# Attention over edges: one VectorE instruction for both halves in four places, and ScalarE's four exponentials in a row

### What does this kernel compute?

```python
w_m = (efeat @ W_msg + b_msg).reshape(E, in_f, -1)
w_a = (efeat @ W_attn + b_attn).reshape(E, in_f, -1)
h_src = feat[src][:, :, None]
e1 = w_m * h_src
e2 = w_a * h_src
seg_max = jax.ops.segment_max(e2, dst, num_segments=N)
ex = jnp.exp(e2 - seg_max[dst])
denom = jax.ops.segment_sum(ex, dst, num_segments=N)
attn = ex / denom[dst]
ft = jax.ops.segment_sum(e1 * attn, dst, num_segments=N)
return ft.sum(axis=1)
```

### What was edited?

VectorE's penalty add, difference, part product and ratio were one instruction for each half u; each becomes one instruction over both halves, with the penalty row broadcast. The semaphores count accordingly: ScalarE waits once for both halves' differences, and runs the exponentials in the order `ex` of half 0, `ex` of half 1, `p_keep` of half 0, `p_keep` of half 1 (before: `ex` and `p_keep` of half 0, then of half 1). The part product waits for the first two, each half's scans for its own `p_keep`. The elements computed are the same.

```diff
@@ -617,7 +617,7 @@
 
             def sum_inputs(c, i, k):
                 since(pe, rows_in, 2 * c)
-                pe.wait_ge(ratio_in, 2 * c + 2)
+                pe.wait_ge(ratio_in, c + 1)
                 for t in range(C):
                     for u in range(2):
                         mm = nc.tensor.matmul(p_out[:, t, :], ratio[:, u, t * P:(t + 1) * P], sel[:],
@@ -652,10 +652,12 @@
                 since(act, x_done, 2 * c + u - 1)
                 nc.scalar.copy(hb[:, u], p_hb[:]).then_inc(hb_in, 1)
 
-            def exponentials(c, u):
-                act.wait_ge(args_in, 2 * c + u + 1)
-                nc.scalar.activation(ex[:, u], arg[:, u, 1], ACT.Exp).then_inc(exp_done, 1)
-                nc.scalar.activation(p_keep[u][:], arg[:, u, 0], ACT.Exp).then_inc(exp_done, 1)
+            def exponentials(c):
+                act.wait_ge(args_in, c + 1)
+                for u in range(2):
+                    nc.scalar.activation(ex[:, u], arg[:, u, 1], ACT.Exp).then_inc(exp_done, 1)
+                for u in range(2):
+                    nc.scalar.activation(p_keep[u][:], arg[:, u, 0], ACT.Exp).then_inc(exp_done, 1)
 
             def inverse(c, k, u):
 
@@ -684,8 +686,7 @@
                 c, i, k = at(0)
                 if at(1):
                     place_sources(*at(1))
-                exponentials(c, 0)
-                exponentials(c, 1)
+                exponentials(c)
                 if at(1):
                     take_spread(*at(1), 0)
                     take_spread(*at(1), 1)
@@ -703,9 +704,8 @@
 
             def ratios(c, i, k):
                 since(v, out_in, c)
-                for u in range(2):
-                    v.wait_ge(inv_in, 2 * c + u + 1)
-                    tt(ratio[:, u], num[:, u, k], inv[:, u], ALU.mult).then_inc(ratio_in, 1)
+                v.wait_ge(inv_in, 2 * c + 2)
+                tt(ratio[:], num[:, :, k], inv[:], ALU.mult).then_inc(ratio_in, 1)
 
             nc.vector.memset(zeros[:], 0.0).then_inc(zeros_in, 1)
 
@@ -731,23 +731,19 @@
                     v.wait_ge(x_done, 2 * c + u + 1)
                     st.did(scan(now[u][:, 1:W + 1], pen[:, k], mxv[:, u, 1], was[u], ALU.add, ALU.max))
                 st.wait()
-                st.did(tt(mxv[:, 0, 0], now[0][:, 0:W], pen[:, k], ALU.add))
-                tt(mxv[:, 1, 0], now[1][:, 0:W], pen[:, k], ALU.add).then_inc(pen_read, 1)
-                st.wait()
-                tt(arg[:, 0], mxv[:, 0, 0:2], now[0][:, 1:W + 1].rearrange("p (o x) -> p o x", o=1).to_broadcast([P, 2, W]),
-                   ALU.subtract).then_inc(args_in, 1)
+                tt(mxv[:, :, 0], top[:, :, k, 0:W], pen[:, k:k + 1].to_broadcast([P, 2, W]), ALU.add).then_inc(pen_read, 1)
                 v.wait_ge(pen_read, c + 1)
-                tt(arg[:, 1], mxv[:, 1, 0:2], now[1][:, 1:W + 1].rearrange("p (o x) -> p o x", o=1).to_broadcast([P, 2, W]),
+                tt(arg[:], mxv[:, :, 0:2], top[:, :, k, 1:W + 1].rearrange("p u (o x) -> p u o x", o=1).to_broadcast([P, 2, 2, W]),
                    ALU.subtract).then_inc(args_in, 1)
                 if at(-1):
                     ratios(*at(-1))
+                v.wait_ge(exp_done, 4 * c + 2)
+                tt(part[:], mxv[:, :, 2], ex[:], ALU.mult).then_inc(part_in, 1)
                 for u in range(2):
-                    v.wait_ge(exp_done, 4 * c + 2 * u + 1)
-                    tt(part[:, u], mxv[:, u, 2], ex[:, u], ALU.mult).then_inc(part_in, 1)
-                    v.wait_ge(exp_done, 4 * c + 2 * u + 2)
+                    v.wait_ge(exp_done, 4 * c + u + 3)
                     scan(den[:, u, k], p_keep[u][:], ex[:, u], den[:, u, 1 - k, W - 1:W],
                          ALU.mult, ALU.add).then_inc(den_in, 1)
-                    v.wait_ge(part_in, 2 * c + u + 1)
+                    v.wait_ge(part_in, c + 1)
                     st.did(scan(num[:, u, k], p_keep[u][:], part[:, u], num[:, u, 1 - k, W - 1:W], ALU.mult, ALU.add))
                 st.wait()
                 if k == 1:
@@ -1852,7 +1848,7 @@
 
 
 
-STEPS_FT, STEPS_AT, STEPS_MS, STEPS_GF, STEPS_NB, STEPS_NG = 6, 14, 114, 14, 17, 40
+STEPS_FT, STEPS_AT, STEPS_MS, STEPS_GF, STEPS_NB, STEPS_NG = 6, 12, 114, 14, 17, 40
 
 INPUTS = ("x", "src_s", "dst_s", "next_s", "src_b", "dst_ext", "src_rows", "ef_t", "ea_t", "wgt", "w_att", "root_w",
           "edge_w", "w1", "b1", "w2", "b2", "w1b", "w2b", "w3", "b3", "wl1", "bl1", "wl2", "bl2", "wl3", "bl3", "ident", "sel", "before",
```

### What does the profiler show before the change?

The page is one execution under the profiler, slowest core; times in us unless marked ns, Lnnn a source line. Parts: engine busy times, 40 slices in busy tenths (PEclk is TensorE's granted clock), DMA queues, the critical chain, the costliest instruction groups (busy, mean ns, idle before and its releaser), DMA issues. The chain is left out here.

```text
span 6145.5 us, 56550 instructions
## 1 busy us (share of the span) xinstructions
PE 2895.6 (47%) x11892; PEld 1751.6 (29%) x11892; DVE 3960.9 (64%) x7151; ACT 1407.9 (23%) x3210; POOL 4454.5 (72%) x4040
## 2 busy tenths in 40 slices
PE   0777777777761010101037770001322344449998
PEld 0444444444430010101025550000111222224444
DVE  7999998999887555555547765553444222348886
ACT  1444444444430000000000000000111111125555
POOL 0777777777777888888867757776777577678883
PEclk9999999999999999999999999999999999999999
DMA  5222222222222222222210002222222222255552
GB/s 218 70 54 54 54 54 54 54 54 54 54 45 56 36 28 36 28 36 28 28 10 16 17 19 28 31 31 32 36 30 35 29 36 36 35 138 146 165 148 86
DMA packets 443729, 337.73 MB, mean 55 GB/s; under 512 B 291023, under 2 KB 397760, under 8 KB 443038
## 3 DMA queue, kind: packets, MB, share of 16 engines
q0 software_dynamic: 178432, 81.58, 13.1%
q1 hardware_dynamic: 211192, 232.33, 12.0%
q10 hardware_dynamic: 54054, 23.29, 1.3%
HBM read 190.56 MB, written 152.56 MB: 56 GB/s over the span
## 5 line engine op out<-in xcount | busy, mean ns | idle before, releaser
L614 PE MATMUL p_w<-att_ef,att_w 17*128 17x512 f32 x784 | 704.2, 1075 | 199.7 <-DMA att_ef<-in_ef_t 123.4
L830 POOL DMA_INDIRECT l_nodes<-ms_total,ms_to x392 | 615.9, 1571 | 133.2 <-issue 121.5
L561 POOL DMA_INDIRECT att_xsr<-x_and_h,att_xsi x392 | 450.1, 1148 | 265.9 <-DMA att_xsi<-in_src_s 147.0
L861 PE MATMUL p_ms<-one_only,ms_same_before 128*128 128x49 bf16 x392 | 85.5, 218 | 1072.3 <-DVE ms_same_before L950 1072.3
L570 POOL DMA_INDIRECT att_xdr<-in_x,att_xdi x392 | 448.3, 1144 | 119.5 <-issue 118.9
L1257 POOL DMA_INDIRECT g_rows<-t3a_rows,g_idx x392 | 400.2, 1021 | 173.2 <-issue 121.0
L579 POOL DMA_INDIRECT att_nodes<-att_rows,att_end x392 | 420.2, 1072 | 131.6 <-issue 120.1
L1615 POOL DMA_INDIRECT final_nodes<-fs_rows,end_f x392 | 419.8, 1071 | 119.5 <-issue 119.5
L1257 POOL DMA_INDIRECT g_rows<-t3b_rows,g_idx x392 | 402.2, 1026 | 135.8 <-issue 125.4
L815 POOL DMA_INDIRECT ms_a<-att_nodes,ms_idx x392 | 400.3, 1021 | 138.2 <-issue 104.5
L1257 POOL DMA_INDIRECT gf_rows<-t_rows,gf_idx x392 | 390.2, 995 | 133.7 <-issue 124.7
(11 more groups left out here) (336 smaller groups left out, 7973.3 us busy)
## 6 DMA issues: line engine op xcount, KB each, us to landing
final_nodes<-att_zeros SPq DMA_DIRECT2D x98, 512.0 KB, 2.7
ng_f<-final_nodes SPq DMA_DIRECT2D x56, 896.0 KB, 5.9
ms_srow<-in_src_rows SPq DMA_DIRECT2D x28, 896.0 KB
x_and_h<-ft_row ACTq DMA_DIRECT2D x14, 896.0 KB, 3.6
att_pen<-pen_row SPq DMA_DIRECT2D x98, 128.0 KB, 3.3
t3c_rows<-g_row SPq DMA_DIRECT2D x28, 448.0 KB
fs_rows<-t3c_rows POOLq DMA_DIRECT2D x28, 448.0 KB
ft_x<-in_x SPq DMA_DIRECT2D x14, 448.0 KB
```

Of the source, the lines that this page charges most:

```text
L561: nc.gpsimd.indirect_dma_start(out=xs_rows[:, k, t, :], out_offset=None, in_=d["xh"][:, :], in_offset=bass.IndirectOffsetOnAxis(ap=xs_idx[ ...
L614: mm = nc.tensor.matmul(p_w[u][:, q, :], weights[:, (2 * q + u) * P:(2 * q + u + 1) * P], ef[:, k, :], start=True, stop=True)
L830: nc.gpsimd.indirect_dma_start(out=d["a1"][:, :], out_offset=bass.IndirectOffsetOnAxis(ap=to_idx[:, g, t:t + 1], axis=0), in_=total[:, g, ...
```

### How fast was the old version?

| | |
|---|---|
| time before, median of 3 runs | 6147.85 us (6147.02 to 6151.58) |
| profiled execution | 6147.27 us, span 6145.5 us |
| GpSimd busy over the span | 4454.5 us (72%) |
| VectorE busy over the span | 3960.9 us (64%) |
| ScalarE busy over the span | 1407.9 us (23%) |
| attention: first and last store of a chunk (L675) | 189.0 and 1828.8 us, 98 stores |
| 190 to 1830 us, busy | VectorE 1498.39, GpSimd 1285.77, TensorE 1207.82, ScalarE 689.40 us |
| 200 to 1900 us, ScalarE's L647 waits for the gathered source rows | 765.3 us |

### Faster or slower?

The kernel needs nearly the same time, 0.34% more.

The changed kernel takes 6166.74 us (median of 7 runs, 6159.4 to 6185.4) against 6148.44 us before (median of 7, 6147.02 to 6151.72): ratio 1.0034, 95% interval 1.0022 to 1.0046 (the ratio is taken over all runs; the two medians alone give 1.0030). So the change makes the kernel slower by 0.3%, little but clear of the noise. The profiled execution took 6159.4 us, 12.1 us more than that of before. All of it is in the attention stage: its last store (L677 now) is issued at 1841.2 instead of 1828.8 us.

What follows compares the result with a forecast made beforehand. GpSimd was taken to bound the attention stage; VectorE's 58 us saving lay off the bound and counted nothing. Longer stretching of gathers, +0.2 us a chunk or +20 us on 6148.44 us, gave 6167 us, range 6100 to 6235.

Steps and rivals of the forecast that it cites:

- GpSimd as the bound: Attention stage: GpSimd's gathers and scatters wait for no other engine and set the pace, one chunk every 16.9 us.
- 58 us taken off VectorE: Attention stage, VectorE: four mergers each save about 0.15 us, 0.59 us a chunk, 58 us in all, off the bound.
- VectorE shuts GpSimd out while it reads two operands from SBUF: Attention stage: a gather begun during such an instruction waits for its end; one took 1.97 us, the next 0.94 us.
- One long difference holds longer than two short ones: At the merged difference: an estimated 2.29 us holds GpSimd longer than two of 1.22 us with a gap between.
- +0.2 us a chunk from falling into step: Attention stage: gathers fall in step with VectorE, period 16.35 to 17.55 us; stretching grows 0.2 us a chunk, +20 us.
- its strongest rival: Gathers lock onto ends of fewer, longer instructions, only the long difference costs: 16.35 us a chunk, about 6095 us; faster 0.28.

### Why was the prediction right in its time and in its bound, and wrong in where the holds grow?

**The main cause.** In the attention stage GpSimd's twelve indirect issues a chunk set the pace, and the change alters by how much VectorE holds them up. An issue that begins after VectorE has started an instruction that reads two operands from SBUF is held until about the end of that instruction, so it loses most when it begins just after that start. The change shifts VectorE's instructions against the issues, and most of the growth lies at the two scans of the running maximum, 0.48 to 0.85 us a chunk. The held time, that by which issues last longer than an undisturbed 0.945 us (gather) or 0.97 us (scatter), grew from 1.82 to 2.09 us a chunk in the timelines from 250 to 1770 us; with the excesses under 0.15 us, which this leaves out, it grew from 2.01 to 2.18. Over the whole stage the three groups of issues (source gathers, target gathers, scatters) were busy 1318.6 us before and 1331.4 us after, 12.8 us more, where the two profiled executions differ by 12.1 us and the medians by 18.3 us (6148.44 to 6166.74 us). Of eight kernels (that of before, the changed one, and six with parts put in, taken out or moved) seven fall in the order of their held time: 1.43 us a chunk took 6108 us, 1.51 took 6110, 1.80 took 6143, 1.82 took 6148, 1.86 took 6154, 2.09 took 6167, 2.25 took 6180. Only the kernel with a copy added to VectorE stands a little out (1.40, 6111 us); there VectorE has hardly any wait left (7.5 us before the part product, 123.1 us in the changed kernel), which may be why.

**GpSimd as the bound: right.** With one target gather a chunk instead of four, the kernel before fell from 6151 us (its median beside this run) to 6056 us, and only then did GpSimd wait for rows (244.4 us) and VectorE no longer for the exponentials. With all gathers in place the rival, a longer chain of VectorE and ScalarE, is out: a copy of 0.6 us a chunk added to VectorE made the changed kernel faster, 6111.29 us, where that chain would have given about 6225 us (6166.74 plus 98 times 0.6).

**58 us taken off VectorE: wrong.** The prediction took each merger's gain as twice the short duration less the long one, 0.15 us. With one target gather a chunk instead of four, GpSimd is out of the way and such a gain would show in full; there the kernel before took 6056.38 us and the changed one 6056.19 us, and VectorE's idle time grew by only 5.6 us. Two penalty adds of 0.69 us start 0.61 us apart: the end of one instruction's span overlaps the next, so what looks like a fixed cost of each was hidden before the merger. In one chunk of these two kernels it was 4.69 us from the start of the penalty add to the start of the first part product before, and 4.77 us after. The error did no harm to the sum, because the prediction had placed the saving off the bound. The Trainium skill, page "Perfetto Trace Analysis", section "Optimizing Scalar/DVE Operations", puts VectorE's cost for each instruction on SBUF at about 60 ns, with a profiled latency of twice that because half of it overlaps with the next instruction. Of the overlap the trace agrees (0.69 us long, 0.61 us apart). By the page's 60 ns four mergers would give an estimated 24 us over 98 chunks where VectorE paces, and none of it was measured.

**VectorE shuts GpSimd out while it reads two operands from SBUF: right.** A gather that begins during the long difference took 2.01 us; with one of the difference's operands in PSUM, a gather that began 1.11 us into it took 0.94 us. The prediction saw a held gather of the kernel before end 0.90 us after the difference; by its rows (1041.72 + 1.22 and 1041.78 + 1.97) it is 0.81 us, so that, with 0.94 us for a free gather, it went on an estimated 0.13 us before the end of the difference's span, not at it. The Trainium skill, page "SBUF — State Buffer", section "Who interferes with whom", says that a VectorE instruction with two SBUF inputs contends with a GpSimd instruction that reads SBUF, and the page's section "Summary: rules for kernel authors" that the second one to issue blocks until the first is done. The trace agrees where GpSimd is the second, 0.94 us free and about 2.0 us held, for indirect transfers, which take their row numbers from SBUF; it shows the same for VectorE's scans with two SBUF inputs (1.92 us held). It does not agree where VectorE is the second: in the changed kernel, 250 to 1770 us, 87 long differences began while an issue was running; all of them lasted 2.29 us and began 1.25 to 1.27 us after the penalty add in front of them, so none was held up. The first of these sections also says of a probe that `tensor_tensor` did not stall DMA; here the difference, a `tensor_tensor`, held the issues of DMA, and the measurement decides.

**One long difference holds longer than two short ones: wrong.** The hold at the difference was 1.03 us a chunk before and 1.06 us after, and the kernel before with the merged difference alone took 6154.19 us against 6152.16 us of the kernel before, run beside it (ratio 1.0002, 0.9992 to 1.0012). An issue comes every 1.25 us. One goes through just ahead of the difference, the next is held for the rest, about 2.29 less 1.25 us; two short ones also held one issue for 1.03 us. Nor did the other merged instructions hold longer: the part product went from 0.31 to 0.18 us a chunk, and penalty add and ratio held nothing before or after.

**+0.2 us a chunk from falling into step: the sum was right (18.3 us over 98 chunks is 0.19), its place was not.** The prediction expected the growth at the merged instructions. What grew was the hold at the scans of the running maximum, which the change doesn't touch: 0.48 to 0.85 us a chunk, less 0.13 us at the part product. It hangs on tenths of a microsecond: a gather that began 0.12 us before the scan took 0.96 us (in the kernel with the difference split), one that began 0.12 us after took 1.92 us (in the changed one). Moving the scans back by 0.6 us, with a copy put ahead of them, brought the hold there to 0.39 us and the time to 6111.29 us. Because the steps between those edges are so fine, that the median came within 1 us of the forecast is luck; its own runs spread over 26 us. The gain that the prediction gave as its strongest rival, about 6095 us, did not come with the whole change, but parts of it came near (6108.07 and 6110.41 us).

**Which part of the change does it.** The merged part product with the four exponentials in a row, put alone into the kernel before, gains: 6110.41 us (0.9933), since the two short part products' hold of 0.31 us a chunk is gone. The merged difference alone does nothing that shows (6154.19 us). Penalty add, ratio and part product merged without the difference gain as much as the part product alone: 6108.07 us. The loss shows where penalty add, difference and ratio are merged together: without the part product they give 6180.12 us, with it the 6166.74 us of the change. In both the difference itself holds hardly more than before (1.07 and 1.06 against 1.03 us a chunk). What grew is the hold at the part products in the one (0.31 to 0.67) and at the scans in the other (0.48 to 0.85), whose phase against GpSimd's issues has changed. Whether the loss needs both penalty add and ratio was not run, and why these mergers set that phase, step by step, stays open.

### What carries over to other kernels?

Where GpSimd issues indirect transfers without a pause, count its issue time in the trace, not VectorE's busy time: what VectorE's instructions with two SBUF operands hold up is the cost, and it depends on when they start against the issues, so that removing one hold can pass it on to the next such instruction (with one operand of the difference in PSUM 1.06 us a chunk went from the difference, and 0.95 us came back at the ratio). Price a merger of back-to-back VectorE instructions by the distance of their starts, not by the difference of their durations. And try the parts of a bundled change apart: here one part alone gained 40 us while the whole lost 18 us.

### What did the runs show of the hardware that was not expected?

One merged VectorE instruction of 1,024 elements a partition cost VectorE as much as two of 512 in a row: 6056.19 against 6056.38 us where VectorE paces. More work on VectorE, a copy of 0.68 us a chunk, made the program faster by 55 us (6111.29 against 6166.74 us), as the holds that it shifted fell from 2.09 to 1.40 us a chunk. A VectorE instruction that began while an indirect issue was running was not held by it (all 87 such differences lasted 2.29 us). And a VectorE instruction of the same 2.29 us holds an indirect issue or not, by where its second operand lies: about 2.0 us with both in SBUF, 0.94 us with one in PSUM.
